# Pairwise-interaction tower: W in 3 DMAs instead of 15, all other constants and the dense inputs in one

**Trace summary.** How to read it: one execution, slowest core, us unless ns; L and a number is a source line. 1 busy time by engine, 2 the same in 40 slices (tenths; PEclk the granted TensorE clock), 3 DMA queues, 4 the chain that set the end, 5 groups by cost and what they waited for, 6 DMA issues and landing times.

```text
span 185.6 us, 3051 instructions; the slowest of 8 cores (180.1 to 185.6 us)
## 1 busy us (share of the span) xinstructions
PE 106.1 (57%) x856; PEld 66.8 (36%) x856; DVE 70.9 (38%) x88; ACT 78.4 (42%) x528; POOL 112.9 (61%) x140
## 2 busy tenths in 40 slices
PE   0001111031111111114646999999999999999995
PEld 0000000010000000001524555555676778887682
DVE  0000000000000000000209898999999798978011
ACT  0022111021111111010009998989898989854111
POOL 4777777777877777840207695959595958622000
PEclk9999999999999999999999999999999999999999
DMA  4999999931111111110000000000000000000000
GB/s 35 265 303 319 332 317 312 321 113 28 28 28 26 23 28 30 28 21 0 0 0 4 0 2 5 0 0 2 4 0 4 2 7 0 5 0 0 4 0 0
DMA packets 5506, 12.04 MB, mean 65 GB/s; under 512 B 2161, under 2 KB 2162, under 8 KB 5362
## 3 DMA queue, kind: packets, MB, share of 16 engines
q1 hardware_dynamic: 3442, 9.76, 16.8%
q0 software_dynamic: 2048, 2.10, 5.8%
HBM read 11.85 MB, written 0.00 MB: 64 GB/s over the span
## 4 chain that ended last, share of the span: by engine, by line
another core or an unknown queue 51%; PE 44%; DVE 2%; issue 1%; ACT 0%; DVEq 0%; ACTq 0%
PE left L475 15%; PE left L462 12%; PE side L489 9%; PE left L508 4%; PE left L455 2%; PE left L553 2%; DVE flat L395 1%; DVE tall L401 1%; PE left L557 0%; PE side L503 0%; ACT h2T L363 0%; PE left L559 0%; ACT y_sb L365 0%; DVEq L411 0%
## 5 line engine op out<-in xcount | busy, mean ns | idle before, releaser
L395 DVE TENSOR_TENSOR flat<-left,rows 128x1024 f32<-128x1024 f32 x30 | 36.5, 1217 | 100.3 <-remote 95.9
L297 POOL DMA_INDIRECT rows<-tbl,ids_sb x64 | 60.6, 946 | 18.6 <-issue 17.0
L330 ACT ACTIVATE flat<-flat 128x64 f32<-128x64 f32 x240 | 57.5, 245 | 5.1 <-DVE flat L395 5.1
L437 PE MATMUL side<-ident,rows 128*128 128x128 f32 x32 | 14.3, 447 | 69.2 <-DMA rows<-tbl,ids_sb 48.5
L330 ACT ACTIVATION_READ_ACCUMULATOR flat<-flat 128x1 f32 x240 | 45.7, 191 | 0.0
L475 PE MATMUL left<-x,w 64*128 64x256 f32 x248 | 34.5, 399 | 7.1 <-DVE flat L395 4.0
L306 POOL TENSOR_TENSOR flat<-flat 128x256 f32<-128x256 f32 x30 | 21.9, 730 | 23.8 <-DVE flat L395 23.7
L323 ACT ACTIVATE x<-side 128x128 f32<-128x128 f32 x32 | 8.9, 277 | 60.8 <-PE side L437 39.5
L437 PEld LDWEIGHTS side<-ident,rows 128*128 128x128 f32 x32 | 5.8, 182 | 77.4 <-issue 77.4
L462 PE MATMUL left<-w,x 64*128 64x512 f32 (+2 forms) x192 | 31.4, 438 | 0.8 <-ACT x L323 0.7
L475 PEld LDWEIGHTS left<-x,w 64*128 64x128 f32 x248 | 23.2, 191 | 20.3 <-issue 18.7
(11 more groups left out here) (31 smaller groups left out, 26.2 us busy)
## 6 DMA issues: line engine op xcount, KB each, us to landing
w<-w_cross SPq DMA_DIRECT2D x15, 512.0 KB, 6.8
rows<-tbl,ids_sb POOLq DMA_INDIRECT x64
w_sb<-w SPq DMA_DIRECT2D x1, 1024.0 KB
w_sb<-w SPq DMA_DIRECT2D x1, 512.0 KB
w_own_sb<-w_own SPq DMA_DIRECT2D x1, 256.0 KB
ids_sb<-ids SPq DMA_DIRECT2D x1, 32.0 KB, 1.8
z<-dense SPq DMA_DIRECT2D x1, 16.0 KB
w_sb<-w SPq DMA_DIRECT2D x1, 1.0 KB
```

What stands on the lines that cost most here:

```text
L297: pool.indirect_dma_start(rows[:, t, f, :], None, tables[f], bass.IndirectOffsetOnAxis(ap=ids[:, t, f:f + 1], axis=0),).then_inc(rows_load ...
L330: last = nc.scalar.activation(pair, pair, ACT.Copy, accum_out=z[:, t, c, at + r:at + r + 1])
L395: nc.vector.tensor_tensor(out, factors, right, ALU.mult).then_inc(prod_ready, 1)
L437: nc.tensor.transpose(x_ps[:, i % K1, :], pair, ident[:, :]).then_inc(x_in_psum, 1)
```

**Starting point.**

| | us |
|---|---|
| median of 3 runs | 187.39 (187.09 to 188.1) |
| time of the profiled execution | 187.15 |
| its span on the slowest core (core 3) | 185.6 |
| spans of cores 0 to 7 | 182.9, 185.3, 182.7, 185.6, 182.3, 180.1, 182.3, 180.9 |
| busy in the span: TensorE, GpSimd, ScalarE, VectorE | 106.1, 112.9, 78.4, 70.9 |

**Computes.**

```python
# ids (2048, 32), 32 tables (1000..125000, 64), W (496, 64, 64), dense_ctx (2048, 16)
e = stack([tbl_f[ids[:, f]] for f in range(32)], axis=1)          # (2048, 32, 64)
idx_i, idx_j = triu_indices(32, k=1)                              # 496 pairs
left = einsum('bpd,pde->bpe', e[:, idx_i], W)
z = sum(left * e[:, idx_j], axis=-1)                              # (2048, 496)
h = concatenate([z, dense_ctx], axis=1)                           # (2048, 512)
h = maximum(h @ W_top1 + b_top1, 0)                               # 512
h = maximum(h @ W_top2 + b_top2, 0)                               # 256
y = h @ W_top3                                                    # (2048, 1)
```

**Change tried.** W is loaded in three DMAs of ten cells (20 KB per partition, 2.6 MB each) instead of fifteen of two (4 KB per partition, 512 KB each). The seven DMAs of `w_own`, the dense inputs, `w1`, `w2`, `w3`, `b1` and `b2` become one, from one DRAM tensor `rest` into one tile of 3,624 columns (1.9 MB), with one semaphore. The dense inputs were written by their DMA straight into `z`; now GpSimd copies them from the tile into `z`, after its last gather and ahead of its part in the steps.

```diff
--- before.py
+++ after.py
@@ -143,13 +143,19 @@
 ARRIVALS = [(t, m) for t in range(TB) for m in range(NM - 1, -1, -1)]
 
 
-W_PIECES = [2] * 15
+W_PIECES = [10] * 3
 W_BEGIN = [sum(W_PIECES[:c]) for c in range(len(W_PIECES) + 1)]
 assert W_BEGIN[-1] == len(W_CELLS)
 
 
 def w_piece(i):
-    return i // 2
+    return sum(b <= i for b in W_BEGIN) - 1
+
+
+
+REST = [("w_own", NM // 2 * D), ("w1", NCH * H1), ("w2", K1 * H2), ("w3", K2), ("b1", K1), ("b2", K2), ("dense", TB * ND)]
+REST_BEGIN = {name: sum(n for _, n in REST[:i]) for i, (name, _) in enumerate(REST)}
+REST_SIZE = sum(n for _, n in REST)
 
 
 
@@ -162,14 +168,8 @@
     dram = lambda name, shape, dt=F32: nc.dram_tensor(name, shape, dt, kind="ExternalInput").ap()
     tables = [dram(f"tbl_{f}", (TABLE_ROWS[f], D)) for f in range(F)]
     ids_in = dram("ids", (P, TB, F), I32)
-    dense_in = dram("dense", (P, TB, ND))
     w_in = dram("w_cross", (P, len(W_CELLS), BANK))
-    w_own_in = dram("w_own", (P, NM // 2, D))
-    w1_in = dram("w1", (P, NCH, H1))
-    w2_in = dram("w2", (P, K1, H2))
-    w3_in = dram("w3", (P, K2))
-    b1_in = dram("b1", (P, K1))
-    b2_in = dram("b2", (P, K2))
+    rest_in = dram("rest", (P, REST_SIZE))
     y_dram = nc.dram_tensor("y", (1, ROWS), F32, kind="ExternalOutput").ap()
 
     with ExitStack() as ctx:
@@ -183,20 +183,22 @@
         picks = sb("picks", [P, 2 * 32])
         x = sb("x", [P, NM, TB, P])
         w = sb("w", [P, len(W_CELLS), BANK])
-        w_own = sb("w_own_sb", [P, NM // 2, D])
+        rest = sb("rest_sb", [P, REST_SIZE])
         flat = sb("flat", [P, NFLATS, 2 * BANK])
         tall = sb("tall", [P, NTALLS, 2 * BANK])
         lent = sb("lent", [P, NLENTS, 2 * BANK])
         z = sb("z", [P, TB, FLAT_CHUNKS, P])
         zT = sb("zT", [P, NCH, TB, P])
-        w1 = sb("w1_sb", [P, NCH, H1])
-        w2 = sb("w2_sb", [P, K1, H2])
-        w3 = sb("w3_sb", [P, K2])
-        b1 = sb("b1_sb", [P, K1])
-        b2 = sb("b2_sb", [P, K2])
         h1T = sb("h1T", [P, K1, ROWS])
         h2T = sb("h2T", [P, K2, ROWS])
         y_sb = sb("y_sb", [1, ROWS])
+
+        part = lambda name: rest[:, REST_BEGIN[name]:REST_BEGIN[name] + dict(REST)[name]]
+        w_own = part("w_own").rearrange("p (j d) -> p j d", d=D)
+        w1 = part("w1").rearrange("p (c n) -> p c n", n=H1)
+        w2 = part("w2").rearrange("p (c n) -> p c n", n=H2)
+        w3, b1, b2 = part("w3"), part("b1"), part("b2")
+        dense = part("dense").rearrange("p (t n) -> p t n", n=ND)
 
         left = ps("left", [P, NLEFT, 2, BANK])
         side = ps("side", [P, 2, BANK])
@@ -210,9 +212,8 @@
         ids_loaded = sem("ids_loaded")
         rows_loaded = [sem(f"rows_loaded{i}") for i in range(len(ARRIVALS))]
         w_loaded = [sem(f"w_loaded{c}") for c in range(len(W_PIECES))]
-        w_own_loaded = sem("w_own_loaded")
-        dense_loaded = sem("dense_loaded")
-        top_loaded = sem("top_loaded")
+        rest_loaded = sem("rest_loaded")
+        dense_ready = sem("dense_ready")
         ident_zeroed = sem("ident_zeroed")
         ident_ready = sem("ident_ready")
         picks_ready = sem("picks_ready")
@@ -239,7 +240,6 @@
         y_in_psum = sem("y_in_psum")
         y_ready = sem("y_ready")
         y_stored = sem("y_stored")
-        N_TOP = 5
 
         def flat_products(k):
             return flat[:, flat_before(k) % NFLATS, :]
@@ -270,13 +270,7 @@
             for c in range(len(W_PIECES)):
                 part = slice(W_BEGIN[c], W_BEGIN[c + 1])
                 sp.dma_start(w[:, part, :], w_in[:, part, :]).then_inc(w_loaded[c], 16)
-            sp.dma_start(w_own[:, :, :], w_own_in).then_inc(w_own_loaded, 16)
-            sp.dma_start(z[:, :, FLAT_CHUNKS - 1, P - ND:P], dense_in).then_inc(dense_loaded, 16)
-            sp.dma_start(w1[:, :, :], w1_in).then_inc(top_loaded, 16)
-            sp.dma_start(w2[:, :, :], w2_in).then_inc(top_loaded, 16)
-            sp.dma_start(w3[:, :], w3_in).then_inc(top_loaded, 16)
-            sp.dma_start(b1[:, :], b1_in).then_inc(top_loaded, 16)
-            sp.dma_start(b2[:, :], b2_in).then_inc(top_loaded, 16)
+            sp.dma_start(rest[:, :], rest_in).then_inc(rest_loaded, 16)
             sp.wait_ge(y_ready, 1)
             sp.dma_start(y_dram, y_sb[:, :]).then_inc(y_stored, 16)
             sp.wait_ge(y_stored, 16)
@@ -298,6 +292,9 @@
                         rows[:, t, f, :], None, tables[f],
                         bass.IndirectOffsetOnAxis(ap=ids[:, t, f:f + 1], axis=0),
                     ).then_inc(rows_loaded[i], 16)
+            pool.wait_ge(rest_loaded, 16)
+            pool.wait_ge(picks_ready, 1)
+            nc.gpsimd.tensor_copy(z[:, :, FLAT_CHUNKS - 1, P - ND:P], dense).then_inc(dense_ready, 1)
             for k in range(NSTEP):
                 if STEPS[k][0] == "flat":
                     n = flat_before(k)
@@ -355,7 +352,7 @@
             nc.scalar.activation(zT[:, NCH - 1, :, :], z_ps, ACT.Copy).then_inc(z_ready, 1)
             act.wait_ge(tall_summed, NTALL // TURN)
             nc.scalar.activation(zT[:, TALL_CHUNKS - 1, :, :], sum_ps[:, :, :], ACT.Copy).then_inc(sums_ready, 1)
-            act.wait_ge(top_loaded, 16 * N_TOP)
+            act.wait_ge(rest_loaded, 16)
             act.wait_ge(h1_in_psum, 1)
             for q in range(K1 // 2):
                 nc.scalar.activation(h1T[:, q, :], h1_ps[:, q, :], ACT.Relu, bias=b1[:, q:q + 1]).then_inc(h1_by_act, 1)
@@ -418,7 +415,7 @@
             for k in range(NSTEP - END_LAG, NSTEP):
                 if STEPS[k][0] == "flat":
                     end_sums(k)
-            dve.wait_ge(top_loaded, 16 * N_TOP)
+            dve.wait_ge(rest_loaded, 16)
             dve.wait_ge(h1_in_psum, 2)
             for q in range(K1 // 2, K1):
                 nc.vector.tensor_scalar(h1T[:, q, :], h1_ps[:, q, :], b1[:, q:q + 1], 0.0, ALU.add, ALU.max).then_inc(h1_by_dve, 1)
@@ -449,7 +446,7 @@
                 s = FLAT_CELLS[c]
                 at = left_at(k)
                 if s[0] == "own":
-                    pe.wait_ge(w_own_loaded, 16)
+                    pe.wait_ge(rest_loaded, 16)
                     for j in range(NM // 2):
                         for h in range(2):
                             last = nc.tensor.matmul(at[:, h, j * D:(j + 1) * D], x[halves(h), 2 * j + h, t, :],
@@ -496,7 +493,7 @@
                 pe.wait_ge(summed_by_act, steps)
                 pe.wait_ge(summed_by_dve, steps)
                 if c == FLAT_CHUNKS - 1:
-                    pe.wait_ge(dense_loaded, 16)
+                    pe.wait_ge(dense_ready, 1)
                 if c:
                     pe.wait_ge(z_ready, c)
                 for t in range(TB):
@@ -529,7 +526,7 @@
                     sum_tall(given)
                     given += TURN
             pe.wait_ge(prod_ready, dve_before(NSTEP - 3))
-            pe.wait_ge(top_loaded, 16 * N_TOP)
+            pe.wait_ge(rest_loaded, 16)
             for c in range(TALL_CHUNKS - 1):
                 pe.wait_ge(sums_ready, c + 1)
                 layer1(c, c == 0, False)
...
+            "rest": np.concatenate(weights + [a["dense_ctx"][mine].reshape(TB, P, ND).transpose(1, 0, 2).reshape(P, -1)], axis=1),
```

More of the change, by code:

```diff
@@ L592 @@
     shared["w_cross"] = np.ascontiguousarray(w_cross)
-    shared["w_own"] = np.ascontiguousarray(np.concatenate([even, odd]))
-    shared["w1"] = np.ascontiguousarray(a["W_top1"][np.array(z_rows)].reshape(NCH, P, H1).transpose(1, 0, 2))
-    shared["w2"] = np.ascontiguousarray(a["W_top2"].reshape(K1, P, H2).transpose(1, 0, 2))
-    shared["w3"] = np.ascontiguousarray(a["W_top3"].reshape(K2, P).T)
-    shared["b1"] = np.ascontiguousarray(a["b_top1"].reshape(K1, P).T)
-    shared["b2"] = np.ascontiguousarray(a["b_top2"].reshape(K2, P).T)
+    weights = [np.concatenate([even, odd]).reshape(P, -1),
+               a["W_top1"][np.array(z_rows)].reshape(NCH, P, H1).transpose(1, 0, 2).reshape(P, -1),
+               a["W_top2"].reshape(K1, P, H2).transpose(1, 0, 2).reshape(P, -1),
+               a["W_top3"].reshape(K2, P).T, a["b_top1"].reshape(K1, P).T, a["b_top2"].reshape(K2, P).T]
     in_maps = []
@@ L604 @@
             "ids": np.ascontiguousarray(a["ids"][mine].reshape(TB, P, F).transpose(1, 0, 2)),
-            "dense": np.ascontiguousarray(a["dense_ctx"][mine].reshape(TB, P, ND).transpose(1, 0, 2)),
+            "rest": np.concatenate(weights + [a["dense_ctx"][mine].reshape(TB, P, ND).transpose(1, 0, 2).reshape(P, -1)], axis=1),
         })
```

**Outcome.** Run time went up by 1.3%.

| | before | changed |
|---|---|---|
| median, us | 187.64 | 190.25 |
| span of cores 0 to 3 in the profiled execution | 182.9, 185.3, 182.7, 185.6 | 185.8, 188.8, 185.0, 188.4 |
| span of cores 4 to 7 | 182.3, 180.1, 182.3, 180.9 | 182.8, 180.7, 181.5, 180.1 |

The changed kernel is slower: ratio 1.0126, 95% interval 1.0076 to 1.0176. Both medians are of four executions made beside each other. The ratios leave out slow executions, in which two or four cores of one die lost several microseconds, mostly at a lower granted clock: one of the changed kernel's four, at 199.3 us (without it the median is 190.07 us), two of the four with more completion signals, at 202.2 and 202.5 us, and one each with W in three long DMAs alone, the merged constants alone and each transpose twice. Only cores 0 to 3, one die of the chip, lost time, 2.3 to 3.5 us each.

The account below looks back on a forecast made before the run. Two stages in a row were taken as the bound: GpSimd's gathers to about 84 us, then TensorE from about 101 us. Hidden copy and fewer waits summed to 0 to -0.3 us; forecast 187.2 us, range 184.4 to 188.7.

Parts of the forecast that it names:

- the DMAs' own end: Loading stage: DMA engines full at first (316 GB/s from 10 to 20 us), 28 GB/s from 42 us on; bytes stay.
- GpSimd's pace: Gather stage: 64 gathers at 1.21 us each, 77 us after the ids, unaltered by bigger transfers.
- The rival that it priced: Loading stage: long packets slow 27 gathers from 1.21 to 1.4 us, +5 us, 192 us; any slowdown over 0.5% had 0.15.
- The copy of the dense inputs: GpSimd, between last gather and first addition: wait and copy of 128x32 elements, hidden in a gap of 8.3 us.
- The few tenths that it gave to twelve waits fewer on TensorE: TensorE loses twelve waits on W that had long been met: a few tenths of a microsecond at most.
- over 40 us of slack: Weights: DMA rate is down to the gathers' own from 42 us, first matmul reading W starts at 84.25 us.
- its sum: Whole kernel: all terms of the change together give 0 to -0.3 us.
- the delays of cores 1 and 3: VectorE's late first multiplies (core 3: 88.29, then 97.14 us), called start-up jitter, cause unknown; losing them would give 184.4 us.

Follow-up runs that it names:

- more completion signals: The kernel before with 32 more DMAs of 16 bytes, two after each of the transposes 16 to 31; 187.35 and 187.46 us in the two executions that count.

**Why the prediction was wrong: work that was late but off the path was paid for later.**

**Main cause.** W's DMAs of ten cells have lines of 20 KB for each partition, and these, not the number of DMAs and not the merged constants, make the kernel slower. W in three such DMAs alone gave 1.0099 of the time before, the merged constants alone 0.9997, and the changed kernel with its three DMAs made of lines of 4 KB, for which W was laid out anew in DRAM, 0.9925, against 1.0126 with lines of 20 KB: about 4 us, of which no run separates the layout's share. The loss is paid on the four cores of one die (spans +2.3 to +3.5 us, the other die -0.8 to +0.6 us), at the handover from the gathers to the steps.

**Right: the DMAs' own end and GpSimd's pace.** The prediction held that bigger transfers leave GpSimd's issue of gathers alone. They do: 0.94 us each with 0.27 us between, last one at 80.86 us instead of 80.35 us on core 1. That half microsecond is there at the first gather already, which waits for the ids; over the cores it starts at 3.6 to 4.4 us in both kernels. The rival that it priced, a slower GpSimd and 192 us, did not happen. The copy of the dense inputs took 0.21 us after the last gather, and hid. The few tenths that it gave to twelve waits fewer on TensorE no run shows by themselves.

**The step that failed: "over 40 us of slack".** From the 40 us between the end of the loads and the first matmul that reads W, the prediction concluded that the weights belong to no stage that sets the time, and its sum has no term for what they do to the gathers' data. The weights have that slack. The gathers that share the DMA engines with them have it too, in the sense that they catch up by 48 us. In the trace's DMA records a packet of W took 0.96 us in place of 0.16 us (medians, core 1), and the transposes, which came about 6 us after the end of their gather's issue on GpSimd in the kernel before, came up to 14.7 us after it (core 1). By 26 us TensorE had made 3 transposes instead of 6, and between 37 and 48 us it made 10 instead of 7. This rearrangement was taken to be free, and on one die it isn't. The Trainium skill, "DMA: Bandwidth & Descriptors", section "Queues, rings and completion order", says that an engine takes turns between its queues a whole packet at a time. The trace agrees: the packets take six times as long and the gathers' data are held up, although the weights' queue takes no more of the engines' time in all (15.8% of the span instead of 16.8%).

**What it costs there.** On the cores of one die signals from and to TensorE come late from some point on: ScalarE starts 1.04 us after a transpose's end instead of 0.1 us. I call it the late state. In the kernel before it began with the first step, at about 86 us, and in the changed kernel at about 74 us on core 1, so the last five transposes and the first step were slow as well: VectorE's second flat multiply started at 100.88 us instead of 96.89 us, while on core 5 of the other die it went from 91.74 to 92.38 us. Two kernels show that transposes in a late burst and more work on TensorE both bring it on earlier. With short lines and all transposes held back until the loads were done, the affected cores took 193.2 to 196.3 us and the others 179.4 to 182.7 us. With every transpose issued twice, the signals unchanged, they took 201.4 to 208.3 us against 180.9 to 183.0 us. In the late state one transpose takes about 2.9 us, more than the 2.43 us between arrivals, so a backlog grows until the gathers are over.

**Why being late early costs time later.** This is argued from these numbers, not shown by itself. As an estimate, let each transpose on that die add one to a stock, from which one is cleared every 2.9 us, the pace of a transpose in the late state. With all transposes held back, the stock of core 7 stood at 8.6 when the first signal came late. In the kernel before, core 1 comes to 7.8 with its last transpose and is late only from the first step on; in the changed kernel it comes to 9.2 at 73.9 us, where its late signals begin. With three DMAs of 4 KB lines it comes to 7.8, and is late only from the first step on too. The difference arises between 14 and 31 us: there the changed kernel has nothing to clear for 5.4 us in all, the kernel before never. Time lost to clearing is not got back by catching up, so 5.4 us would be paid later; 4.0 us were, at the second multiply.

Two kinds of run don't fit the count as it is. With every transpose issued twice the stock was at 11.5 when the first signal came late. And with every second transpose left out it stood at 1 after the last one, and the late state came all the same: in the kernel before at the second multiply (97.12 us on core 1, 90.79 us on core 5), after 16 matmuls of the steps, which may fill the stock as well; in the changed kernel even at the first matmul of the steps (87.38 us on core 1, 83.62 us on core 5). One of these two kernels lost clock on top. So what fills up and what is cleared stays open.

**The other step that failed: the delays of cores 1 and 3 were taken for jitter.** The prediction saw them (a multiply at 97.14 us on core 3, 91.74 us on core 5), allowed that they might vanish, and gave no price to their growth. They are no jitter: in all runs of the kernel before the odd cores of one die had spans of 185.3 to 186.6 us and those of the other 179.7 to 181.0 us. The slowest core set the time by this wait, so it was the first thing that any shift of TensorE's work could enlarge.

**What the change could have given.** With the merged constants and W's lines of 4 KB, three DMAs in place of fifteen were about 1.4 us faster (ratios 0.9925 and 0.9997): the spans of cores 1 and 3, which set the time, fall by about 1.4 us. W was laid out anew in DRAM for it as well, so how much of this the number of DMAs gives is not shown. The long lines cost about 4 us against that kernel.

**To carry to other kernels.**

When loads with much slack share the DMA engines with small gathers, merge the DMAs but keep the lines short: here, all with the merged constants, 3 DMAs with 4 KB lines (W laid out for them in DRAM) gave 185.91 us, 15 with 4 KB lines 187.38 us, 3 with 20 KB lines 190.25 us. Compare the cores of the two dies before calling a wait jitter; where the same kernel has a wait of 5 us more on one die in every run, ask what that wait feeds on and price its growth. Work that catches up off the critical path isn't free until the stage behind it is seen to start at the old time on every core.

**What the runs showed that I had not expected.**

The die with the late signals isn't the same on every chip: cores 0 to 3 on one, cores 4 to 7 on another, with the kernel before at 187.41 and 187.71 us. The trace of that die also holds far fewer records of semaphore signals than that of the other:

```
records of semaphore signals, by core     0     1     2     3     4     5     6     7
kernel before                           841   795   848   793  2057  2057  2058  2057
transposes held back, other chip       1773  1773  1772  1773   971   884   953   874
```

In every kernel here the die with fewer records is the one with the late state. What released an instruction is inferred from these records, so on that die "issue" and "remote" in the brackets above say little. The Trainium skill, "NOTIFIC — the notification-queue block", section "Overflow: three behaviours, one of which stalls the engine", describes records that are dropped where a ring in memory is full, and a pipeline inside the block that holds its producers back and loses none. Both together would fit: a slow path for records on one die, lost records of signals, and a TensorE that has to wait after a number of instructions. The traces show the counts, not either behaviour. All times of cores here are of recorded runs, so whether the recording causes the late state stays open; so does what ends it at 94 to 97 us in most of these kernels, some 14 us after the last gather was issued.

Doubling 32 transposes of 0.45 us, almost all in idle time, lengthened the spans by up to 22 us on one die and by at most 1.5 us on the other. And GpSimd's gathers have two paces by core, not by kernel: 1.25 us each on cores 0, 2, 4 and 6 and 1.22 us on the odd ones, on average over the stage, which ends 2 to 3 us later on the even cores. On the die without the late state the even cores are the slower ones, by about 2 us.
